# Moving the transpose of the match matrix and the copy of mixed matches from engines to DMA, with shifted stages

## What was changed

Three things change. The transpose of `eq` into `eq_t` is one DMA transpose issued by SP, in place of 8 TensorE transposes and a ScalarE copy per tile. The two copies that fill `ot_mix` are two DMAs issued by SP, in place of ScalarE copies for tiles 0 and 1 and GpSimd copies for the others. And the stages move: for tiles 2 to 7 the chain begins 10 groups ahead of the tile's first group and no longer 9, and counting stands 6 groups behind that beginning and no longer 4; for tile 0 counting stands behind table 14 and no longer 13; tile 1 keeps its places.

```diff
--- before.py
+++ after.py
@@ -50,11 +50,11 @@
 
 TERMS = 32
 
-NEAR_STAGES = {"sim0": 0, "sim1": 1, "turn": 3, "count": 4, "mix": 6}
-NEAR_BEFORE = 9
-
-NEAR_FIRST = {7: (0, "sim0"), 9: (0, "sim1"), 11: (0, "turn"), 13: (0, "count"), 16: (0, "mix"), 19: (1, "sim0"), 22: (1, "sim1")}
-NEAR_SECOND = {0: "turn", 2: "count", 4: "mix"}
+NEAR_STAGES = {"sim0": 0, "sim1": 1, "count": 6}
+NEAR_BEFORE = 10
+
+NEAR_FIRST = {7: (0, "sim0"), 9: (0, "sim1"), 14: (0, "count"), 19: (1, "sim0"), 22: (1, "sim1")}
+NEAR_SECOND = {2: "count"}
 KEYS_AFTER = [3, 4, 5, 6]
 
 
@@ -273,12 +273,13 @@
             p_sum p_inverse p_scaled at_ready at_hi_ready at_lo_ready res_cleared moved_even moved_odd x2_ready
             ft_ready feat_act feat_dve nrm_ready nrm_inverse kn_ready knt_ready kn_hi_ready kn_lo_ready hi_ready lo_ready
             mk_ready m_ready mt_ready mt_copied f_mixed_ready g_ready table_ready g_summed f_hi_ready f_lo_ready
-            a_ready a_eq et_ready et_copied count_ready ot_ready ot_mixed y_ready y_std y_rstd z_even z_odd l_ready l_added acc_folded l_summed sum_taken
+            a_ready a_eq eq_turned count_ready ot_ready mixed_even mixed_odd y_ready y_std y_rstd z_even z_odd l_ready l_added acc_folded l_summed sum_taken
             out_ready last_out_ready stored_even stored_odd dve_own act_own pool_own"""
         S = {n: sem(n) for n in names.split()}
         stored = [S["stored_even"], S["stored_odd"]]
         u_staged = [S["u_0"], S["u_1"], S["u_2"]]
         moved = [S["moved_even"], S["moved_odd"]]
+        ot_mixed = [S["mixed_even"], S["mixed_odd"]]
 
         class Own:
 
@@ -362,12 +363,34 @@
                     sp.wait_ge(S["v_ready"], (b + 1) * NS)
                     stage(b + U_RING)
                 move(b)
+
+            def turn(tile):
+
+                sp.wait_ge(S["a_eq"], tile * 2 + 2)
+                if tile:
+                    sp.wait_ge(S["ot_ready"], tile * 2)
+                sp.dma_start_transpose(eq_t[:], eq[:].rearrange("p r c -> p (r c)")).then_inc(S["eq_turned"], 16)
+
+            def mix(tile):
+                u = tile % 2
+                sp.wait_ge(S["ot_ready"], tile * 2 + 2)
+                if tile >= 2:
+                    sp.wait_ge(S["y_ready"], (tile - 1) * PAIRS)
+                sp.dma_start(ot_mix[0:64, u], ot[0:64, u, 2:2 + MIXED, :]).then_inc(ot_mixed[u], 16)
+                sp.dma_start(ot_mix[64:P, u], ot[64:P, u, 0:MIXED, :]).then_inc(ot_mixed[u], 16)
+            for t in range(3):
+                turn(t)
+                mix(t)
             for t in range(TILES):
+                if t + 3 < TILES:
+                    turn(t + 3)
                 if t < TILES - 1:
                     sp.wait_ge(S["out_ready"], t + 1)
                 else:
                     sp.wait_ge(S["last_out_ready"], 1)
                 sp.dma_start(out[:, t * STRIDE:(t + 1) * STRIDE, :], out_sb[:, t % 2, :]).then_inc(stored[t % 2], 16)
+                if t + 3 < TILES:
+                    mix(t + 3)
             for u in range(2):
                 sp.wait_ge(stored[u], TILES // 2 * 16)
 
@@ -687,14 +710,9 @@
                         q = slice(tile * P, (tile + 1) * P)
                         ins = three(halves[n], xn_hi[:, ci, q], xn_lo[:, ci, q], kn_hi[:, ci, at], kn_lo[:, ci, at], ci == 0, ci == CH - 1)
                     ins.then_inc(S["a_ready"], 1)
-                elif stage == "turn":
-                    pe.wait_ge(S["a_eq"], tile * 2 + 2)
-                    for t in range(TILES):
-                        ins = tr(halves[0].bitcast(F16)[:, t * P:(t + 1) * P], eq[:, 4 * t:4 * t + 4, :], ident_h[:])
-                    ins.then_inc(S["et_ready"], 1)
                 elif stage == "count":
 
-                    pe.wait_ge(S["et_copied"], tile + 1)
+                    pe.wait_ge(S["eq_turned"], (tile + 1) * 16)
                     for n in range(2):
                         mm(halves[n], earlier[:], eq_t[:, n * 4:n * 4 + 4, :], start=True, stop=True).then_inc(S["count_ready"], 1)
 
@@ -704,7 +722,7 @@
                 if a == 0:
                     pe.wait_ge(S["ot_ready"], tile * 2 + 2)
                 if a == 1:
-                    pe.wait_ge(S["ot_mixed"], tile + 1)
+                    pe.wait_ge(ot_mixed[u], (tile // 2 + 1) * 32)
                 if tile == 0:
                     pe.wait_ge(S["f_lo_ready"], 2 * a + 2)
                 if g in TABLE_BANKS:
@@ -977,7 +995,7 @@
                     at = slice(n * (ROWS // 2), (n + 1) * (ROWS // 2))
                     if tile:
 
-                        dve.wait_ge(S["et_ready"], tile)
+                        dve.wait_ge(S["eq_turned"], tile * 16)
                     V.tensor_tensor(eq[:, at], sim, a_max[:, n].unsqueeze(2).broadcast_to([P, ROWS // 2, COLS]), ALU.is_equal).then_inc(S["a_eq"], 1)
                 elif stage == "count":
 
@@ -1164,16 +1182,6 @@
                 if n == 1:
                     scale_keys(1)
 
-            def near(tile, stage):
-                u = tile % 2
-                if stage == "turn":
-                    act.wait_ge(S["et_ready"], tile + 1)
-                    A(eq_t[:].rearrange("p t n -> p (t n)"), ps[:, NEAR_BANK, :].bitcast(F16), ACT.Copy).then_inc(S["et_copied"], 1)
-                elif stage == "mix" and tile < 2:
-                    act.wait_ge(S["ot_ready"], tile * 2 + 2)
-                    A(ot_mix[0:64, u], ot[0:64, u, 2:2 + MIXED, :], ACT.Copy)
-                    A(ot_mix[64:P, u], ot[64:P, u, 0:MIXED, :], ACT.Copy).then_inc(S["ot_mixed"], 1)
-
             def squares(g):
 
                 act.wait_ge(S["y_ready"], g + 1)
@@ -1197,7 +1205,8 @@
                     A(ssq[:, p % ZR, 1, :], ssq[:, p % ZR, 0, :], ACT.Sqrt, bias=col(C_EPS), scale=1.0 / C).then_inc(S["y_std"], 1)
 
             for kind, *n in order:
-                {"table": table, "keys": keys, "near": near, "group": group}[kind](*n)
+                if kind != "near":
+                    {"table": table, "keys": keys, "group": group}[kind](*n)
 
         @block.gpsimd
         def _(pool):
@@ -1269,13 +1278,6 @@
                 g = g_ring[:, n % GR, :].rearrange("p (o c) -> p o c", o=2)
                 G.tensor_tensor(g, w_taps[:, 2 * pat:2 * pat + 2, :], src.unsqueeze(1).broadcast_to([P, 2, C]), ALU.mult).then_inc(S["g_ready"], 1)
 
-            def mix(tile):
-                u = tile % 2
-                pool.wait_ge(S["ot_ready"], tile * 2 + 2)
-                own(G.tensor_copy(ot_mix[0:64, u], ot[0:64, u, 2:2 + MIXED, :]))
-                G.tensor_copy(ot_mix[64:P, u], ot[64:P, u, 0:MIXED, :]).then_inc(S["ot_mixed"], 1)
-                pool.wait_ge(S["ot_mixed"], tile + 1)
-
             def add(g):
                 tile = g // PAIRS
                 u = tile % 2
@@ -1314,8 +1316,6 @@
                     table(*n)
                 elif kind == "group":
                     group(*n)
-                elif kind == "near" and n[0] >= 2 and n[1] == "mix":
-                    mix(n[0])
 
 
 # ---- launch: each core takes one image; weights, and constants that depend on shapes alone, are repeated
```

## The program it belongs to

```python
def _L1_conv_ref(local_feat, global_feat, pos, W, conv_w, conv_b, ln_gamma, ln_beta):
    ...
    A = jnp.einsum('bnc,cc,bcm->bnm', norm, W, jnp.swapaxes(norm, 1, 2))
    A = A.reshape(b, n, t, nd)
    top_A = jnp.argmax(A, axis=-1)
    top_feat = local_feat[jnp.arange(b)[:, None, None], jnp.arange(t)[None, None, :], top_A]
    x = jnp.swapaxes(top_feat.reshape(b * n, t, c), 1, 2)
    y = lax.conv_general_dilated(x, conv_w, ...)          # 7 taps over t, depthwise
    y = jnp.swapaxes(y + conv_b[None, :, None], 1, 2)
    mu = jnp.mean(y, axis=-1, keepdims=True)
    var = jnp.mean(jnp.square(y - mu), axis=-1, keepdims=True)
    ln = (y - mu) * lax.rsqrt(var + LN_EPS) * ln_gamma + ln_beta
    act = jnp.where(ln >= 0, ln, NEG_SLOPE * ln)
    out = jnp.mean(act, axis=1)
x = x + _L0_conv_ref(_gn(x), ...)     # windowed attention
x = x + _L1_conv_ref(_gn(x), ...)
```

## The kernel as it stood

| quantity | before |
| --- | --- |
| median of 3 runs (lowest to highest) | 382.6 us (380.3 to 384.54) |
| profiled execution, its own time | 381.12 us |
| span of the slowest core in its profile | 379.3 us |
| spans of all cores | 376.4 to 379.3 us |
| busy: PE, DVE, ACT, POOL | 338.9, 277.8, 273.6, 229.0 us |
| granted TensorE clock, all cores | 0.946 to 0.955 of full speed |

### Profiler output for the unedited kernel

One profiled execution on the slowest core, in us unless ns is written; L12 is line 12 of the kernel. 1 busy time (PEld: TensorE's weight loads), 2 busy tenths in 40 slices (PEclk: granted clock), 3 DMA queues, 4 the chain that ended last, 5 costly groups with the idle time before them and its releaser, 6 DMA issues.

```text
span 379.3 us, 7371 instructions; the slowest of 8 cores (376.4 to 379.3 us)
## 1 busy us (share of the span) xinstructions
PE 338.9 (89%) x2642; PEld 192.0 (51%) x2642; DVE 277.8 (73%) x646; ACT 273.6 (72%) x791; POOL 229.0 (60%) x247
## 2 busy tenths in 40 slices
PE   5699889999999977889899998899899999997855
PEld 5573556666666654779243233444444445442424
DVE  2579677778677763577369977879798979888772
ACT  1244778777787755213954659999999999999991
POOL 1363265364453644005999502589998999899984
PEclk9956999999999999996579999999999999999998
DMA  6321001202111011100000000000000000000000
GB/s 127 130 43 42 2 6 25 59 2 57 33 27 29 3 29 29 29 0 2 0 1 2 0 0 1 2 0 8 10 14 0 16 1 14 2 15 0 16 2 28
DMA packets 5507, 7.63 MB, mean 20 GB/s; under 512 B 977, under 2 KB 3412, under 8 KB 5470
## 3 DMA queue, kind: packets, MB, share of 16 engines
q1 hardware_dynamic: 5470, 7.16, 8.2%
HBM read 2.44 MB, written 1.05 MB: 9 GB/s over the span
## 4 chain that ended last, share of the span: by engine, by line
PE 54%; ACT 27%; DVE 12%; issue 3%; DMA 2%; POOL 1%; SPq 1%; DVEq 0%
ACT junk L1182 12%; ACT z_ring L1194 8%; PE ps L663 7%; PE ps L380 7%; PE ps L382 5%; PE ps L381 5%; PE ps L566 4%; DVE z_ring L1017 3%; PE ps L550 3%; PE ps L536 3%; PE ps L514 2%; PE ps L659 2%; DMA x_pix<-in_x 2%; PE ps L420 2%; DVE x L905 2%
## 5 line engine op out<-in xcount | busy, mean ns | idle before, releaser
L1287 POOL TENSOR_TENSOR acc<-z_ring,acc 128x512 f32<-128x512 f32 x69 | 87.7, 1272 | 15.3 <-ACT z_ring L1194 8.3
L1017 DVE SCALAR_TENSOR_TENSOR z_ring<-ps,ssq,rows_bc 128x256 f32<-128x256 f32 x208 | 86.3, 478 | 1.8
L1182 ACT ACTIVATE junk<-ps 128x256 f16<-128x256 f32 x208 | 80.6, 459 | 0.8 <-PE ps L721 0.6
L1194 ACT ACTIVATE z_ring<-z_ring 128x1024 f32<-128x1024 f32 x52 | 59.5, 1150 | 1.1 <-DVE z_ring L1017 1.1
L1182 ACT ACTIVATION_READ_ACCUMULATOR junk<-ps 128x1 f32 x208 | 57.1, 284 | 0.0
L1239 POOL TENSOR_TENSOR big<-big,rz 128x512 f32<-128x512 f32 (+1 forms) x28 | 26.2, 935 | 43.3 <-DVE rz L864 43.3
L718 PE MATMUL ps<-big,ot 128*128 128x512 f16 x104 | 39.5, 380 | 7.4 <-DVE z_ring L1017 7.4
L719 PE MATMUL ps<-big,ot 128*128 128x512 f16 x104 | 39.4, 379 | 0.0
L858 DVE TENSOR_TENSOR big<-ps,big 128x256 f16<-128x256 f32 (+1 forms) x28 | 10.9, 389 | 29.2 <-ACT big L1094 29.2
L1087 ACT ACTIVATE big<-ps 64x512 f32<-64x512 f32 x49 | 28.6, 584 | 2.3 <-PE ps L536 2.0
L1247 POOL TENSOR_TENSOR big<-big 128x256 f32<-128x256 f32 (+1 forms) x28 | 18.4, 656 | 16.3 <-ACT big L1076 16.3
(11 more groups left out here) (210 smaller groups left out, 855.4 us busy)
## 6 DMA issues: line engine op xcount, KB each, us to landing
z_ring<-z_ring SPq DMA_DIRECT2D x7, 256.0 KB, 3.5
x_pix<-in_x SPq DMA_DIRECT2D x4, 256.0 KB, 4.8
res_even<-z_ring SPq DMA_DIRECT2D x4, 256.0 KB, 4.1
out<-out_sb SPq DMA_DIRECT2D x8, 128.0 KB, 2.1
feat<-in_w_qkv SPq DMA_DIRECT2D x1, 768.0 KB, 8.1
res_odd<-z_ring SPq DMA_DIRECT2D x3, 256.0 KB, 4.0
feat<-in_w_out SPq DMA_DIRECT2D x1, 256.0 KB, 3.0
group_avg<-in_group_avg SPq DMA_DIRECT2D x1, 128.0 KB
```

The lines of the kernel that those rows point to most:

```text
L1017: last = V.scalar_tensor_tensor(z_ring[:, slot, u, at], ps[:, pair_bank(2 * p + u), at], ssq[:, slot, 2, n:n + 1], rows_bc[:, 0, :], ALU.m ...
L1182: last = A(junk[:, g % 4 * 2 + o, :], ps[:, pair_bank(g), o * C:(o + 1) * C], ACT.Square, accum_out=ssq[:, g // 2 % ZR, 0, n:n + 1])
L1194: A(z, z, ACT.Prelu, alpha=NEG_SLOPE).then_inc(S["l_ready"], 1)
L1287: G.tensor_tensor(acc[:, u, :], *terms, ALU.add).then_inc(S["l_added"], 1)
```

## Expected

The prediction took ScalarE to bound the groups, 69.69 of 70 us busy. Waits at sim0 add 21.9 us and removed ScalarE copies take off 8.9: 13 us more, 395 us, range 386 to 404.

## Timing with the edit

Run time went up by 7.3%.

| quantity | before | after |
| --- | --- | --- |
| median (lowest to highest) | 383.57 us (380.3 to 387.65) | 410.75 us (407.23 to 412.64) |
| profiled execution, its own time | 381.12 us | 410.01 us |
| span of the slowest core; median of each die | 379.3 us; 377.2 and 377.9 | 408.1 us; 402.6 and 402.4 |
| first to last squares of that core (start to start) | 226.0 to 367.4: 141.4 us | 228.8 to 394.5: 165.7 us |

The changed kernel is slower: the ratio to the kernel before is 1.0729, with a 95% interval of 1.061 to 1.0847. The direction was forecast; the measured time lies above the forecast range of 386 to 404 us.

What follows compares the result with a forecast made beforehand.

Steps and rivals of the forecast that it cites:

- The direction: Whole kernel: slower by over 1%, given 0.80; within 1% was given 0.07, faster by over 1% 0.13.
- That TensorE's lead would not cover the waits: At sim0 in the groups: ScalarE has no later work without the next pair, so waits leave it idle 21.9 us.
- The rival: In the groups: TensorE's lead, five PSUM pairs, covers most waits; 8.9 us come off, 375 us; faster by over 1%: 0.13.
- The price of a wait: ScalarE idle at sim0: 4.9 us for count in the same group, 2.4 in adjoining ones, three each, 21.9 us.
- its 0.2 us for VectorE's reciprocal: In a same-group wait, between ScalarE's root and VectorE's normalising of 1.66 us: the reciprocal takes 0.2 us.
- The gain from ScalarE's copies: In the groups: seven eq_t copies of 1.03 us and tile 1's two ot_mix copies of 0.85 leave ScalarE, 8.9 us.
- That the DMA transpose would be hidden: Between eq and count: about four groups, 10 us, hide the transpose; any excess over 10 us adds at each tile.
- its 13 us more: Whole kernel: 21.9 us of waits less 8.9 us of ScalarE copies, 13 us more, giving 395 us.

## Looking back

### Why the direction was right and the size wrong

**Main cause.** The change set the counting of earlier matches of one tile (`count`) and the first similarity stage of the next tile (`sim0`) into the same group three times and into adjoining groups three times. `sim0` writes the PSUM bank that VectorE still has to read, and TensorE takes its work in the order of the program, so it stood six times until ScalarE had finished its group and VectorE had normalised and selected. ScalarE, the limit of this stretch (69.69 of 70 us busy before), then had nothing to do for 31.2 us in the changed kernel, against 0.6 us before. With the stages alone moved, and transposing and copying left on the engines, the time was 417.2 us; with the DMAs alone, and every stage where it had stood, 379.5 us; the kernel before took 383.6 us and the changed one 410.75. So the placing of the stages costs the time, and the DMAs give a little: about 4 us (1%) with the old places, some 6 with the new.

**That TensorE's lead would not cover the waits: right.** The prediction named the places where `count` and the next `sim0` meet: the groups 9, 22 and 35, and the adjoining groups 2/3, 15/16 and 28/29. ScalarE's six long gaps are there and nowhere else. The rival, that TensorE's lead of up to five pairs in PSUM covers them and 375 us come out, fails because the work that TensorE waits for comes behind ScalarE's own last work of the group: the lead only lets TensorE arrive at the wait earlier, and when the wait ends ScalarE has used up every pair that was made.

**The price of a wait: this step missed.** The prediction put 4.9 us of idle ScalarE on a wait in the same group and 2.4 us on one in adjoining groups, 21.9 us in all, with `sim0` and the pair behind it at the durations of rows in which TensorE had been working all along. The gaps of the slowest core were 7.04 us three times, 4.03 once and 2.34 twice, 29.8 us. What made the difference is the clock: after standing 5.08 us TensorE was granted 0.50 of full speed, and `sim0` took 2.54 us and not 1.30, the pair with its hand-over to ScalarE 1.95 and not 1.06, together 2.1 us more. When overwritten matmuls kept TensorE working through the waits, the granted clock over sim0 and the pair was 1.00, the gaps were 4.93 and 2.34 us, and the kernel took 398.2 us and not 410.75: within 4 us of the 395 forecast. Of this difference 8.2 us lie between the first and the last squares of ScalarE, and that is what the half clock is worth; 3.5 us come from the late beginning of one core, told below. The Trainium skill, TensorE: Matmul & The Clock Gate, Part 1, describes this: an array that stands idle falls back to 1.2 GHz and gets 2.4 GHz back by being busy. The trace agrees: 0.50 after the stand of 5.08 us, and 1.00 again after a stretch of work.

**Smaller terms.** ScalarE ends each group with one root, so the distance from root to root is the length of a group. Four roots in the kernel before:

```profile
259.05 0.30 ACT L1197 ACTIVATE ssq<-ssq,cols 128x4 f32<-128x4 f32 x1
...
262.07 0.29 ACT L1197 ACTIVATE ssq<-ssq,cols 128x4 f32<-128x4 f32 x1
...
264.63 0.32 ACT L1197 ACTIVATE ssq<-ssq,cols 128x4 f32<-128x4 f32 x1
...
268.10 0.35 ACT L1197 ACTIVATE ssq<-ssq,cols 128x4 f32<-128x4 f32 x1
```

The distances are 3.02 us (a group in which TensorE, busy with a similarity stage, comes late), 2.56 (the steady run) and 3.47 (a group with a copy of the transposed matches). Each gap of the changed kernel is followed by a slower group: it is 3.02 us long, 0.46 us more than steady, which makes 2.8 us for six. The kernel before had five groups of that length and some slightly long ones, 2.8 us in all, so this cancels. Two trifles of the prediction's sum: its 0.2 us for VectorE's reciprocal stands in none of its rows (the trace has 0.18), and 382.6 and 13 us are 395.6 and not 395.

**The gain from ScalarE's copies: nearly right.** The prediction took off 8.9 us, the durations of ScalarE's seven copies of the transposed matches and two mixing copies in the groups. In the kernel before, a group with a copy of the transposed matches has its roots 3.47 us apart and not 2.56, six times 0.91 us; the group with the mixing copies of tile 1 has 4.45, 1.89 us more; the copy of tile 1's transposed matches costs 0.5. That is 7.9 us. The sum for the slowest cores of the two profiles then comes out: root to root, the six groups with a gap and the six behind them take 65.8 us, 35.1 more than twelve of 2.56; less 7.9 for the copies and less 2.8 for other long groups of the kernel before, 24.4 us, and the distance from first to last squares grew by 24.3 (141.4 to 165.7 us).

**That the DMA transpose would be hidden: right for this placing.** It takes 3.1 us to landing and counting waited for it once, 0.2 us. But the slack that the prediction gave it, four groups or 10 us, was too generous, since it ignored that TensorE runs about two groups ahead of VectorE, which writes the matches. With the DMAs kept and the stages put back, so that counting stood three groups behind the second similarity stage, VectorE completed the matches 5.2 us after the similarities, TensorE was ready to count 2.1 us later, and it waited up to 1.07 us for the transpose; of 7.9 us of copies only 2.7 were left as gain in the groups. The mixing DMAs, 96 KB each, land in 2.1 us. The Trainium skill, DMA: Bandwidth & Descriptors, Anatomy of one DMA, puts the fixed part at about 2.0 us for a DMA that GpSimd issues; these are issued by SP, and their 2.1 us, moving included, lie close to it.

**What the rest is.** The median rose by 27.2 us, the medians of the dies by about 25 us, and the span of the slowest core from 379.3 to 408.1 us, by 28.8. Of these, 24.3 us lie between first and last squares, 2.8 ahead of them and 1.7 behind. Behind them the last 20 summing matmuls took 7.42 us at a clock of 0.74 over the tail, where they took 6.11 us at 0.84 before. The prediction had nothing for either end. Against its 13 us more, 15.8 us are missing: 7.9 in the six gaps, 1.0 in the copies, 4.5 at the two ends, and some 2.4 in short stands and slower work right beside the gaps.

The late beginning is that of one core. Core 4 had its first squares at 228.8 us, the others between 221.0 and 223.8 (before: 222.7 to 226.0 on all cores). It began its tables with the others (181.3 us, against 179.1 to 181.6). Then one VectorE instruction of the table stage (`big` from `z_ring` and `big`, 128x512) took 6.38 us, from 192.26 on, where its like took 0.68 to 1.84 us on the other cores. TensorE stood 3.89 us behind it, a stand that no other core shows, and then had a clock of 0.79 from 200 to 210 us, where the others had 1.00. The only other core with such an instruction in a table stage is the slowest one of the kernel with the stages alone moved (6.39 us, first squares at 232.2). GpSimd was at work for all but the last 0.6 of the 6.38 us; whether that held the instruction up, and whether the moved stages make such a case likelier, was not tested.

### What to carry to other kernels

When stages of a software pipeline are moved, list for every shared buffer which group its last reader and its next writer stand in, after the move, for all tiles; starts that are rounded (here 13, 19, 26, 32, 39, 45) make some distances shorter than others. An in-order engine that reaches the writer pays the whole chain to the reader, and its lead does not help if that chain passes through the engine that is the limit.

Price a new wait of TensorE of some 5 us with the work behind it at half clock, not at the durations of rows in which it was busy; for one of 2.5 us give a range, as either clock followed here. And count the slack of a DMA between engines from the engine that runs ahead, not from the distance in the program: here two of the three groups between were already used up by TensorE's lead.

### What was not expected of the hardware

Waits of TensorE of nearly the same length were followed by different clocks. On the slowest core of the changed kernel the granted clock was 0.51 and ScalarE's gap 4.03 us after a wait of 2.46 us, and 1.00 with gaps of 2.34 us after 2.50 and 2.49 us. Over its eight cores, 20 of 24 waits of 2.46 to 2.51 us were followed by gaps of 2.33 or 2.34 us and four by gaps of 3.33 to 4.03 us, while all 24 waits of 5.08 to 5.11 us left the first matmul behind them at 0.61 us and not 0.38, and a gap of 7.02 to 7.05 us.

In the changed kernel with counting one group sooner, the stretches behind four waits of 2.38 to 2.49 us had a clock of 0.50, 0.68, 0.50 and 1.00 and the gaps were 3.82, 3.57, 3.86 and 2.34 us. Behind the first two of these the clock fell only when TensorE was at work again: the first three and the first four matmuls still took 0.38 or 0.39 us, later ones 0.63. So a stand of 2.5 us is worth 2.3 or up to 4.0 us to what follows. The Trainium skill, TensorE: Matmul & The Clock Gate, Part 1, says that the number of matmuls at the low clock differs between runs of one kernel. The rows here show a difference within one execution too, and in whether the clock falls at all.

With 96 matmuls that compute nothing put into the waits, the changed kernel took about 3% less (ratios to the kernel before of 1.0402 and 1.0729); 8.2 us of that, 2%, lie between first and last squares and are the filling's own.
